# Gathers ahead of weight adds on GpSimd, and other places for VectorE's turns, in a recommender tower

## What was changed

On GpSimd, the eight gathers for the first half of field 2 are issued ahead of the two adds for Q6, and the second half is no longer cut in two by the adds for P4. VectorE turns field 2 at steps 9, 12, 20 and 22 in place of 13, 15, 17 and 19, and field 3 at 24, 25, 27 and 31 in place of 22, 23, 25 and 27.

```diff
-TURNS_AT = {1: (3, 4), 2: (13, 15, 17, 19), 3: (22, 23, 25, 27), 4: (35, 37, 39, 41),
+TURNS_AT = {1: (3, 4), 2: (9, 12, 20, 22), 3: (24, 25, 27, 31), 4: (35, 37, 39, 41),
...
             for i in range(2):
                 gather_quarter(i)
-            for h in range(2):
-                add_piece(0, Q6, h)
             pool.wait_ge(rows2_ready, 1)
             gather_half(2, 0)
             for h in range(2):
+                add_piece(0, Q6, h)
+            for h in range(2):
                 add_piece(0, Q7, h)
-            gather_half(2, 1, range(4))
+            gather_half(2, 1)
             for h in range(2):
                 add_piece(0, P4, h)
-            gather_half(2, 1, range(4, 8))
             gather_half(3, 0)
             gather_half(3, 1)
             gather_half(4, 0)
```

## The computation

```python
e = stack([tbl_f[ids[:, f]] for f in range(8)], axis=1)        # 512 x 8 x 1024
t = tanh(relu(e[:, not_idx] @ Wn1 + bn1) @ Wn2 + bn2)
iv = e.at[:, not_idx, :].set(t)
def pair_fuse(pairs, W1, b1, W2, b2):
    v = concatenate([iv[:, pairs[:, 0]], iv[:, pairs[:, 1]]], axis=-1)
    return relu(v @ W1 + b1) @ W2 + b2
z = (and_out.sum(axis=1) + or_out.sum(axis=1) + einsum('bfh,f->bh', iv, remaining)) / count
h = maximum(concatenate([z, dense_ctx], axis=1) @ W_top1 + b_top1, 0)
y = maximum(h @ W_top2 + b_top2, 0) @ W_top3
```

## Baseline

| | before |
|---|---|
| time, median of 3 runs | 544.79 us (541.98 to 545.34) |
| profiled execution, its own time | 548.29 us |
| its span | 546.3 us |
| PE busy | 530.2 us, 97% |
| DVE busy | 356.7 us, 65% |
| ACT busy | 248.6 us, 45% |
| POOL busy | 234.7 us, 43% |
| quarter gathers (L490), count, mean | 96, 1.357 us |
| accumulating weight adds (L512), count, mean | 30, 1.627 us |
| VectorE turns (L897), count, mean | 26, 2.153 us |

### One profiled run, no edit

The page is one execution under the profiler, slowest core; times in us unless marked ns, Lnnn a source line. Parts: engine busy times, 40 slices in busy tenths (PEclk is TensorE's granted clock), DMA queues, the critical chain, the costliest instruction groups (busy, mean ns, idle before and its releaser), DMA issues.

```text
span 546.3 us, 6174 instructions
## 1 busy us (share of the span) xinstructions
PE 530.2 (97%) x2392; PEld 440.5 (81%) x2392; DVE 356.7 (65%) x370; ACT 248.6 (45%) x301; POOL 234.7 (43%) x176
## 2 busy tenths in 40 slices
PE   5999989987999999999999999999999999999998
PEld 5988878765888888888888888888888888888885
DVE  6487997968876775888547678742332874245832
ACT  3584666515456644442537444323243432142343
POOL 5548887898117653140087017655445300000000
PEclk9999999997999999999999999999999999999999
DMA  8966956456965675366199425999999972331000
GB/s 268 324 136 146 218 150 209 136 122 146 193 124 170 144 138 167 78 108 123 39 205 319 123 93 176 276 247 247 247 247 247 246 254 79 116 92 40 0 1 0
DMA packets 38607, 87.31 MB, mean 160 GB/s; under 512 B 4305, under 2 KB 4561, under 8 KB 38578
## 3 DMA queue, kind: packets, MB, share of 16 engines
q0 software_dynamic: 18624, 49.29, 41.5%
q1 hardware_dynamic: 19522, 37.51, 21.5%
q10 hardware_dynamic: 432, 0.11, 0.1%
HBM read 86.90 MB, written 0.00 MB: 159 GB/s over the span
## 4 chain that ended last, share of the span: by engine, by line
PE 79%; POOL 13%; issue 3%; DMA 2%; ACT 2%; DVE 1%; ACTq 0%
PE PS L1070 76%; POOL XR L490 12%; POOL WR L512 1%; DMA WR<-weights 1%; DMA XR<-table,rows 1%; PE PS L1248 1%; PE PS L1099 1%; PE PS L1220 1%; ACT WO L598 1%; DMA XR<-ints 0%; PE PS L1255 0%; ACT XR L732 0%; ACT XR L657 0%; DVE WO L804 0%; POOL XR L479 0%
## 5 line engine op out<-in xcount | busy, mean ns | idle before, releaser
L1070 PE MATMUL PS<-XO,WO 128*128 128x512 f32 (+1 forms) x2256 | 508.1, 387 | 8.2 <-DVE WO L804 8.2
L1070 PEld LDWEIGHTS PS<-XO,WO 128*128 128x128 f32 x2256 | 419.7, 189 | 94.3 <-DVE WO L804 9.7
L598 ACT ACTIVATE WO<-WR 128x1024 fp32r<-128x1024 f32 x93 | 98.6, 1060 | 242.0 <-PE PS L1070 226.1
L804 DVE TENSOR_TENSOR WO<-WR,WO 128x1024 fp32r<-128x1024 f32 x93 | 113.9, 1224 | 144.7 <-ACT WO L598 144.5
L490 POOL DMA_INDIRECT XR<-table,rows x96 | 130.3, 1357 | 61.1 <-issue 28.3
L628 ACT ACTIVATE XO<-XR 128x1024 fp32r<-128x1024 f32 (+1 forms) x76 | 79.3, 1045 | 3.2 <-DVE XR L949 3.2
L512 POOL DMA_DIRECT2D WR<-weights x30 | 37.5, 1627 | 86.7 <-DVE WO L804 39.8
L880 DVE TENSOR_TENSOR XO<-XR,XO 128x1024 fp32r<-128x1024 f32 x60 | 73.1, 1220 | 1.0 <-ACT XO L628 0.9
L575 POOL DMA_INDIRECT XR<-table,rows_rest x32 | 52.4, 1638 | 40.2 <-DMA XR<-table,rows_rest 38.0
L897 DVE STREAM_TRANSPOSE XR<-XR 128x1024 f32<-128x1024 f32 x26 | 55.8, 2153 | 3.1 <-DMA XR<-table,rows 3.1
L949 DVE TENSOR_TENSOR XR<-XR 128x1024 f32<-128x1024 f32 (+1 forms) x32 | 38.5, 1216 | 0.0
(11 more groups left out here) (72 smaller groups left out, 113.4 us busy)
## 6 DMA issues: line engine op xcount, KB each, us to landing
WR<-weights SPq DMA_DIRECT2D x71, 512.0 KB, 4.8
WR<-weights POOLq DMA_DIRECT2D x30, 512.0 KB, 7.0
XR<-table,rows POOLq DMA_INDIRECT x110, 4.2
XR<-table,rows_rest POOLq DMA_INDIRECT x32, 12.7
XR<-dense_t SPq DMA_DIRECT2D x3, 32.0 KB, 2.9
XR<-w_dense SPq DMA_DIRECT2D x3, 32.0 KB, 3.1
XR<-ints SPq DMA_DIRECT2D x1, 84.0 KB, 2.1
XR<-identity ACTq DMA_DIRECT2D x1, 64.0 KB, 3.5
```

Of the source, the lines that this page charges most:

```text
L598: nc.scalar.activation(WO[:, n % 2, 0, :], WR[:, slot, :], ACT.Copy).then_inc(w_hi, 1)
L804: V_.tensor_tensor(WO[:, n % 2, 1, :], WR[:, raw_slot(n), :], WO[:, n % 2, 0, :].bitcast(FP32), ALU.subtract).then_inc(w_lo, 1)
L1070: mm = nc.tensor.matmul(PS[:, bank, cols], WO_t[:, slot, ws, i, k, :], XO[:, x0 + k, xs, cols], start=first and k == 0 and n == 0, stop=la ...
```

## Expected

TensorE was taken to set the time, busy for 530.2 us of the 546.3 us span. Savings of 10.2 us on its path, less 2 us for a new short wait, gave 536.5 us as likeliest, range 532 to 543.

## Measured

Run time went down by 1.3%.

| | before | after |
|---|---|---|
| median | 543.87 us (4 runs, 541.98 to 545.34) | 537.15 us (4 runs, 537.05 to 538.06) |
| ratio | | 0.9868, 95% interval 0.9831 to 0.9906 |
| span of the profiled execution | 546.3 us | 535.0 us |
| its mean granted clock | 0.994 | 1.000 |

The kernel is 6.7 us, 1.3%, faster. The profiled executions lie further apart, 11.3 us, since the one of before is among its longest (548.29 us). An execution over 1.5% longer than the fastest of the same kernel in its session is left out of the ratios, here and in the experiments.

What follows compares the result with a forecast made beforehand.

Steps and rivals of the forecast that it cites:

- The long wait of 5.28 us at step 36: TensorE waiting for a late split weight piece: stage 1's adds would come in time, removing the 5.3 us stall.
- The term that was mis-sized: 2 us taken back for a new short wait, such as the second add held in the same VectorE stretch.
- The advance of the queue: GpSimd's work for fields 3 and 4 moves up about 8 us, not 10.95, as the last add may wait again.
- The slow clock: TensorE products at granted clock 0.83 in the window with the 5.3 us stall: an estimated 2 us, gone too.
- The turn places: Two turns of 2.16 us each leave VectorE's work before product 18, removing the 1.62 us stall there.
- The wait of 1.28 us: TensorE's loss after VectorE waits for a gather before its turn at 95.04: 1.28 us, gone.
- The other side: Early gathers delay first weight loads and fourth product's adds; TensorE stalls early, clock drops: about 549 us; slower by over 1% 0.05.

## Afterwards

### Why the prediction was right

The prediction was 536.5 us, from 532 to 543, with 0.80 on faster by over 1%; measured were 537.15 us and a ratio of 0.9868 (0.9831 to 0.9906).

**The main cause.** GpSimd issues all gathers and weight adds in one order and stood idle for 10.95 us behind the copies for the fourth product's adds. Eight gathers now fill that hole, and what follows leaves earlier: stage 1's first adds at 94.55 and 100.10 us instead of from 117.79 us on. With them TensorE's waits for split weights fall from 8.2 to 0.7 us. The order alone, with VectorE's turns left in their old places, took 538.34 us, ratio 0.9869 (0.9828 to 0.9909). The late queue costs something in other executions too: in the profile of a kernel with the old order and one turn moved, the adds left in time, at 104.12 us, and TensorE still waited 4.9 us in five places. In the 17 further executions of the kernel before with a mean clock of 1.00 the median was 542.8 us, still 5.6 us above the changed kernel.

**The long wait of 5.28 us at step 36.** The prediction said that a gather of 14.14 us in front of the adds caused it, while VectorE worked without a break on SBUF operands, and that an earlier queue would pass that stretch. Right, and shown: in the changed kernel the stretch still holds a gather (5.93 us), with the new order alone too (7.06 us), but behind the adds, and no long wait follows. In a kernel that only issues the adds ahead of the last gather, an add took 1.23 us inside such a stretch and the gather behind it 11.60 us, and the wait at step 36 was gone. In a kernel by itself a gather took 0.95 us beside transposes or PSUM operands and 1.97 us beside adds of two SBUF operands, while two weight loads took 1.87 us together. By the Trainium skill's page "SBUF — State Buffer", section "Who interferes with whom", a VectorE instruction with two SBUF inputs contends with a GpSimd instruction that reads SBUF, and not with one that only writes it. That fits all of these rows: the gather here takes its row numbers from an SBUF tile, the add takes none; that this is the reason is argued, not tested. By the Trainium skill's same page, section "Summary: rules for kernel authors", the second of the two to issue waits until the first finishes, which the kernels by themselves bear out; in the whole kernel a hold lasted over twelve instructions. What stretches it there stays open. Waits between the instructions and small memsets were tried and are not it. Where in an add the gather starts is a live candidate: the twelve gathers of 5.9 us or more in all profiles began 0.39 to 0.88 us into an add, and the kernels by themselves hardly reached those places.

**The term that was mis-sized** is small: the prediction took back 2 us for a new wait, with the second add held in the same VectorE stretch. That add took 1.23 us and was not held; the new short waits came to 0.7 us. The total came out right partly by luck. The prediction added up four losses, 1.3 + 5.3 + 2 + 1.6 = 10.2 us, from the profile of one execution of 548.29 us, a long one, and subtracted them from a median of 544.79 us; the 2 us taken back made up for a part of that. In 50 further executions the kernel before had a median of 545.1 us and went from 538.0 to 548.3 us. Against its profiled execution the gain is 11.3 us of span, against its median in the first comparison 6.7 us.

**The advance of the queue.** It was put at 8 us: the hole of 10.95 us less a new wait for a raw buffer. The last gather ahead of stage 1's adds started at 90.34 instead of 103.66 us, 13.3 us sooner. The expected wait did come, 3.57 us before the second add for P4. But the eight gathers with their gaps took 12.2 us out of the queue behind the hole, one of them having been held for 3.06 us, and the other 31 took 36.1 us in place of 40.3, since fewer were held. That gives 12.2 + 4.2 - 3.6 = 12.8 of the 13.3 us.

**The slow clock.** It was put at 2 us. Before, the granted clock fell during the last microsecond of the 5.28 us in which TensorE did nothing, and was 0.50, its 1.2 GHz level, from 126 to 132 us; that cost an estimated 3.0 us, from the time of 21 products there and 35 after. All four executions of the changed kernel have a mean clock of 1.000; before, 33 of 50 are below. That the standstill causes the fall rests on their sequence; the run that was to test it by itself, with products in the wait, was badly sized and shows nothing.

**The turn places.** Taking two turns of 2.16 us out of VectorE's work ahead of step 18 was to remove the wait of 1.62 us there. Shown: with the new order and the old turns of field 2 the wait is back at 1.62 us, and the time is 540.04 us. The turns don't vanish; they go to steps 9 and 12, where VectorE had time (3.08 us of idleness before its split at 47.99 us, of which 0.99 us are left at 47.40 us after). In net the two fields' new places are worth less than that term, some 1.2 us (538.34 against 537.15 us, from different sessions), since they bring 0.7 us of new short waits. They belong together: with field 2's turns alone put back the kernel was slower (540.04 us) than with both put back. Without the new order they cost something early: the turn at step 9 waits 5.21 us for its gathers and TensorE 2.40 us.

**The wait of 1.28 us** behind a turn that waited 3.12 us for its gather: gone, as predicted, with the order alone too. Lateness of the queue has another such place that the profile of before didn't show: in an execution with only one turn moved, TensorE waited 2.09 us at step 20 behind a turn of field 2 that waited 2.88 us.

**The other side**, that the early gathers would hold back the first weight loads, didn't come about: TensorE has no wait from 28.19 to 122.4 us, and its first long run starts 0.6 us sooner.

### What to carry to other kernels

An engine that issues DMAs in program order is a queue: look for the place where its head waits for something, and put work there that waits for nothing, so that everything behind it moves up. Put what another engine waits for ahead of what can be held: here adds in front of gathers, before VectorE goes through a stretch of instructions with two SBUF operands. And a single profile can be a long or a short execution; where a kernel spreads by 10 us, compare the time of the profiled execution with the median before you turn its waits into a forecast.

### What the runs showed of the hardware

- A gather on GpSimd took 0.95 us beside transposes or a PSUM operand, 1.97 us beside adds of two SBUF operands of 1024 columns, at most 1.35 us beside such adds of 700 columns: in these kernels by themselves it ended about 0.9 us after the end of the VectorE instruction that held it.
- In the whole kernels some gathers were held over 4 to 12 such instructions (5.93 to 14.14 us). They were let go at a transpose, at an instruction with a PSUM operand or at a pause of VectorE, and in one case not by six two-column memsets in between. All twelve of these began 0.39 to 0.88 us into an add; fourteen that began 0.05 to 0.21 us into one took 1.90 to 1.99 us. Some others that began late in an add were not held for long, so the rest is not explained.
- An accumulating weight load from GpSimd was not held: 1.23 us in the middle of such a stretch.
- In the kernel before, TensorE's granted clock fell from 1.00 to 0.50 at the end of a standstill of 5.28 us, stayed there until 132 us, about 5.6 us into the next products, and was 1.00 again from 133 us.
